# Products without a reader in seven waits of TensorE

**Trace summary.** One profiled execution on the slowest core, in us unless ns is written; L12 is line 12 of the kernel. 1 busy time (PEld: TensorE's weight loads), 2 busy tenths in 40 slices (PEclk: granted clock), 3 DMA queues, 4 the chain that ended last, 5 costly groups with the idle time before them and its releaser, 6 DMA issues.

```text
span 766.5 us, 11968 instructions
## 1 busy us (share of the span) xinstructions
PE 660.9 (86%) x4634; PEld 465.8 (61%) x4634; DVE 471.5 (62%) x1372; ACT 293.0 (38%) x534; POOL 131.8 (17%) x145
## 2 busy tenths in 40 slices
PE   4589999899685798599999964996699999999997
PEld 2577767476443555355666643575477767767776
DVE  5456778328699656547686568536862585674632
ACT  2347767425021354232222320732523344343431
POOL 4300001005041100201000001400242042241510
PEclk9658999999987899799999986899789999999999
DMA  4730004220000001300011002200000200300000
GB/s 132 164 78 2 1 2 155 97 123 1 0 1 0 1 0 29 136 1 1 2 41 42 1 1 69 69 2 1 0 2 1 110 1 1 111 1 1 2 15 14
DMA packets 12008, 27.07 MB, mean 35 GB/s; under 512 B 816, under 2 KB 10288, under 8 KB 10800
## 3 DMA queue, kind: packets, MB, share of 16 engines
q1 hardware_dynamic: 11808, 26.17, 10.7%
q10 hardware_dynamic: 144, 0.13, 0.1%
HBM read 19.38 MB, written 0.52 MB: 26 GB/s over the span
## 4 chain that ended last, share of the span: by engine, by line
PE 52%; DVE 16%; ACT 2%; issue 1%; POOL 1%; DVEq 0%; ACTq 0%
PE bank L875 52%; DVE V L1335 3%; POOL RS L609 1%; DVE arena L1811 1%; DVE W_scratch L1943 1%; DVE V L1625 1%; DVE XN L1625 1%; DVE arena L1905 1%; DVE st L1328 1%; DVE base L1961 1%; DVE hidden L1796 0%; DVE XN L1335 0%; DVE st L1616 0%; ACT L823 0%; DVE mv L1331 0%
## 5 line engine op out<-in xcount | busy, mean ns | idle before, releaser
L712 ACT ACTIVATE hidden<-bank,small 128x512 f32<-128x512 f32 x154 | 105.6, 687 | 129.2 <-PE bank L875 129.2
L875 PEld LDWEIGHTS bank<-arena,hidden 128*128 128x128 f32 x1024 | 119.5, 194 | 10.4 <-issue 9.1
L875 PE MATMUL bank<-arena 128*128 128x512 f32 (+1 forms) x288 | 123.5, 571 | 1.9 <-DVE arena L1905 1.2
L609 POOL TENSOR_TENSOR RS<-VE,mhalf 128x4 f32<-128x4 f32 (+1 forms) x24 | 28.0, 1166 | 543.0 <-DVE VE L1621 291.9
L875 PE MATMUL bank<-arena,hidden 128*128 128x128 f32 x1024 | 120.1, 277 | 0.0
L875 PE MATMUL bank<-XT,W_scratch 128*128 128x512 f32 x200 | 98.1, 628 | 0.0
L1943 DVE SCALAR_TENSOR_TENSOR W_scratch<-bank,comb,W_scratch 128x128 f32<-128x128 f32 x128 | 36.0, 344 | 79.8 <-PE bank L875 79.7
L875 PEld LDWEIGHTS bank<-arena 128*128 128x128 f32 (+1 forms) x288 | 50.3, 187 | 53.2 <-issue 47.8
L875 PEld LDWEIGHTS bank<-W_scratch,hidden 128*128 128x128 f32 x560 | 66.6, 192 | 20.2 <-issue 12.9
L875 PE MATMUL bank<-W_scratch,hidden 128*128 128x128 f32 x560 | 69.2, 277 | 7.1 <-DVE hidden L1796 4.1
L875 PEld LDWEIGHTS bank<-XT,W_scratch 128*128 128x128 f32 x200 | 37.3, 201 | 37.0 <-issue 32.1
(11 more groups left out here) (237 smaller groups left out, 993.0 us busy)
## 6 DMA issues: line engine op xcount, KB each, us to landing
arena<-w_dram SPq DMA_DIRECT2D x4, 2048.0 KB, 7.9
W_scratch<-w_dram SPq DMA_DIRECT2D x1, 3072.0 KB, 10.1
q<-hidden SPq DMA_DIRECT2D x12, 128.0 KB
W_scratch<-w_dram SPq DMA_DIRECT2D x1, 1536.0 KB, 6.7
k<-W_scratch SPq DMA_DIRECT2D x12, 128.0 KB
q<-W_scratch SPq DMA_DIRECT2D x12, 128.0 KB
W_scratch<-w_dram SPq DMA_DIRECT2D x1, 1344.0 KB, 9.5
small<-small_dram SPq DMA_DIRECT2D x1, 1319.5 KB, 14.4
```

The costliest lines, as they stand in the source:

```text
L609: pool.tensor_tensor(RS[:, 0:n], VE[:, 0:n], mhalf[:, 0:n], ALU.pow).then_inc(rstd_ready, 1)
L712: act.activation(dst, src, func, **kw).then_inc(act_drained, 1)
L875: return pe.matmul(dst, lhsT, rhs, start=start, stop=stop, is_transpose=turn or None, skip_group_check=True)
```

**Timings so far.**

- time before, median of 3 runs: 769.33 us (768.16 to 772.72)
- profiled execution: 768.26 us, span 766.5 us
- busy, share of the span: PE 86%, PEld 61%, DVE 62%, ACT 38%, POOL 17%
- chain that ended last: PE 52%, DVE 16%, ACT 2%, issue 1%, POOL 1%
- TensorE clock granted, mean: 0.919

**Task.**

```python
x = x + tanh(g_xattn[0]) * relative_attention(norm(x), ctx)      # att0: 16 heads, skewed relative bias
x = x + tanh(g_ffn[0]) * top1_moe(norm(x))                       # ffn0: 2 experts and a shared one
x = x + tanh(g_xattn[1]) * attention_over_heads(norm(x), ctx)    # att1: per token, 16 heads x 16 heads
x = x + tanh(g_ffn[1]) * top2_moe(norm(x))                       # ffn1: 6 experts and a shared one
x = x + tanh(g_xattn[2]) * mlstm(norm(x), ctx)                   # att2: gates, decay rows, 4 heads
x = x + tanh(g_ffn[2]) * top2_moe(norm(x))                       # ffn2: 8 experts
x = x + tanh(g_xattn[3]) * retention(norm(x), ctx)               # att3: 16 heads, gate, projection
x = x + tanh(g_ffn[3]) * four_top2_moe_layers(norm(x))           # moe0 to moe3: 4 experts each
```

**Modification.** Ahead of seven steps, TensorE multiplies the identity by the transposed context (128x128 by 128x512, float32) two to seven times into the bank that the step uses next. Nothing reads these products; the step's own first product starts the bank anew. They wait only for that bank to be drained, and stand ahead of the step's own wait.

```diff
+AWAKE = {("hx", "ffn1", 0): 2,
+         ("v0", "att1", 1): 6,
+         ("cols", "att2", 1): 7,
+         ("px", "att3", 0): 3,
+         ("head", "moe0", 0): 7,
+         ("lg", "moe1", 0): 2,
+         ("head", "moe0", 1): 3}
+LATE = {"hx": ("a", "xt"), "hl": ("d", "logits"), "v0": ("s", "out"), "cols": ("d", "cols"), "px": ("a", "yt"),
+        "head": ("a", "xh"), "lg": ("d", "logits"), "hg": ("d", "gates"), "pl": ("d", "proj")}
...
+            def awake(turn, n):
+
+                b_ = bank(turn)
+                for _ in range(n):
+                    mm(b_, ident, CT[:, 0, :], start=True, stop=True)
+
...
             for part, name, hf in steps:
                 at = {k[2:]: v for k, v in turns.items() if k[:2] == (name, hf)}
+                if (part, name, hf) in AWAKE:
+                    awake(at[LATE[part]], AWAKE[part, name, hf])
```

**Forecast.** The prediction took TensorE to bound the end in the touched stretches, by its clock as much as its work. Seven waits summed to 18 us; two thirds, 12 us, gave 757 us, range 750 to 765.

**After the run.** Faster: a run takes 1.0% less time than it did.

The kernel takes 762.69 us (median of 6 runs, 760.11 to 766.70) against 770.77 us before (6 runs, 768.16 to 772.72): 8.1 us less, a ratio of 0.9897 with a 95% interval of 0.9860 to 0.9934. The kernel before ran 40 more times beside the experiments, with medians of 769.41 and 769.47 us; against these the change takes 6.7 to 6.8 us less.

A forecast was written before the change was run, and what follows sets the result against it.

The forecast's parts named there:

- They should delay nothing: At the waits: thirty added products, about 0.9 us each at full clock, fit inside, as 6.3 us in 8.2 us.
- The forecast's way to a loss: Products at low clock overrun the three long waits by 3.7, 3.5, 2.7 us: 780 us; slower by over 1%, chance 0.04.
- The three terms that counted: Gains on the chain forecast at the second wait (v0), att2.1 and moe0.1: 2.4, 4.5 and 3.5 us.
- the four terms for the work behind ffn1.0 hx, att3.0 px, moe0.0 head and moe1.0 lg: Forecast gains on the chain if the clock held: 1.2, 3, 1.9 and 1.5 us.
- the 18 us: Sum of the gains at all seven waits if every clock held, counting only work on the chain.
- the forecast's own table: The prediction's table of the seven waits, from which it took the gain at each, counting only work on the chain.
- Most waits should keep it and not all: Clock at the waits: idle cut to some 2 to 3 us; it had held over 3.02 us, fallen after 2.92.

**Why the prediction was right, and where its sum was off.**

The forecast was 757 us, 12 us less, in a range of 750 to 765; measured were 762.69 us, 8.1 us less than the six runs of before beside it, and 6.7 to 6.8 us less than the medians of 40 more runs of before (769.41 and 769.47 us). The direction, the mechanism and the range held; the size of the gain was put half as high again or more.

A wait is named here as in the diff, with the half behind the point: att1.1 v0 is the step v0 of att1 in the second half. A stretch is the time between the starts of two VectorE steps, mostly norms, that stand in the chain that ended last.

**Main cause.** The products keep TensorE's granted clock at its upper level of 2.4 GHz (1.00) through waits in or just behind which it fell to 1.2 GHz (0.50), and the real products behind run at full speed: the first six records behind v0 take 2.65 us instead of 5.05, the 64 records of y in moe0.1 7.39 instead of 9.02. Three of the seven waits hold nearly all of the gain. Products at att1.1 v0 (six), att2.1 cols (nine, where the change has seven) and moe0.1 head (three) alone gave 762.72 us against 769.47 (0.9908), as much as all seven. Thirty products of 8 columns at the same places gave 769.47 us against 769.41 (0.9998), so neither the added instructions nor their places matter. The Trainium skill, "TensorE: Matmul & The Clock Gate", Part 1 (The HAM clock gate), says of this clock that "the default state is throttled, and activity releases the throttle"; the traces agree, with a granted clock of 0.50 at the end of the idle wait of v0 before, and of 1.00 all through it with six full products.

**"They should delay nothing": right.** The forecast held that the products fit into the waits. The thirty took 28.6 us together (1.96, 5.32, 6.28, 2.74, 6.17, 3.42 and 2.74), and every wait still ended on the other engine, with 1.0 to 2.8 us of idle time left. The forecast's way to a loss was products at the low clock, 1.7 us each, that overrun their waits. Products at that clock were seen at moe1.0 lg alone, where two took 3.42 us and still fitted.

**The three terms that counted came out somewhat smaller.** Forecast 2.4 us at v0, measured 1.9 where the clock held and 0.7 where it fell at the first real products; 4.5 at cols, measured 3.6 to 3.7 (the slow rows themselves add up to 3.5, and the 1.0 us added for what stands between them did not come); 3.5 at moe0.1, measured 2.9. Together that is 8.4 us where all three hold, and less in an execution that loses one.

**The step that failed: the four terms for the work behind ffn1.0 hx, att3.0 px, moe0.0 head and moe1.0 lg.** As work on the chain it was put at 1.2, 3, 1.9 and 1.5 us, 7.6 of the 18 us (for px the forecast's own table gives 2.0 and not 3). The trace of the change gives 0.1 us at px, 0.46 at moe0.0 and nothing at the other two. At hx and px another engine set the time; at moe0.0 and moe1.0 the clock had fallen again before most of the products counted there ran:

- px of att3.0 took 0.66 us instead of 1.12, and pl behind it 1.60 instead of 2.07. Before, they did lie on the chain, by a hair: VectorE took pl's result until 460.35 us, and the norm for att3.1, next in its order, also waited for GpSimd, which had ended at 460.30. The chain before:

```profile
457.65 2.09 PE bank L875 x8
459.83 0.52 DVE W_scratch L1582
460.44 1.12 DVE XN L1625 x4
```

With pl faster, the second path sets the time: VectorE goes from its own products through the residual and the norm's sums to GpSimd and back, and needs nothing of px and pl for it. The norm began 1.01 us earlier, but 0.90 us of that had been won ahead of att2.1. The chain of the kernel after:

```profile
454.13 0.69 DVE arena L1588
454.82 1.04 DVE arena L1829 x4
...
458.32 1.02 POOL RS L619
...
459.43 1.13 DVE XN L1643 x4
```

- At hx the logits came 1.2 us earlier and found VectorE at another norm until 212.0 us, as before; the router's first step began 0.13 us earlier, and the first drain behind the router 0.3 us earlier (219.23 us instead of 219.52). In no kernel was that stretch shorter than the 32.80 us it had without products. In some it was 34.0 to 34.4 us, both with products at hx and without, because the clock then fell at the first products of y0.
- At moe0.0 the stretch won 0.46 us. Seven products held the clock for the first two turns only (0.66 and 0.70 us); the logits took 1.85 us as before. With nine, the logits took 1.03 us, but TensorE then waited 2.59 us for a table load and a drain of ScalarE, the clock fell as its work resumed, and the stretch was 0.25 us longer than before.
- At moe1.0 the logits took 1.05 us instead of 1.87, but px of att3.1 waits for VectorE and not for them. px and pl did set the time there, and the clock had fallen again when they ran (1.12 and 2.08 us). The stretch is 20.71 us before and after.

The forecast cut its 18 us by a third, for waits that lose the clock and for chains of VectorE. Both reasons were right and the cut was too small; uncut, the sum gives 751 us.

**"Most waits should keep it and not all": right, and it changes from execution to execution.** With the idle time that the change leaves, a wait comes out either way. With seven products at cols the row group behind took 2.93 us in the traced run of the change and 1.56 us in that of a kernel with the same seven, both after 2.02 us of idle time. Of twelve runs of that kernel, which had five of the seven waits, three came at 763.4 to 763.8 us and nine at 767.9 to 771.7. With nine products at cols alone and 0.30 us left, all seven runs came at 763.6 to 766.2 us, against 767.3 or more before. At v0, six products and 2.35 us of idle time kept the clock in the traced run of the change (2.65 us) and lost it in two other kernels (4.35 us each). The traced run of the change lost cols, which is worth 3.6, and is 1.3 us above the median. That the fastest of its six runs (760.11 and 760.52 us, with a mean clock of 0.949 against 0.943) held it is argued from their times and clocks; only one of the six has a trace. The same page and section of the Trainium skill say that the window in which the chip watches this activity runs freely and doesn't start anew with a kernel, so that the point of a change differs between runs; that the same work with the same idle time came out both ways fits this, but no run here shows that window.

**What to carry to other kernels.**

Before putting products without a reader into a wait, ask what the first real product behind it releases: they pay only where TensorE's own work sets the end for several microseconds after the wait (here v0, cols and moe0.1), and next to nothing where the next step waits for another engine's chain or table load, even where that chain ends only 0.05 us ahead of TensorE's own. Fill such a wait to its end, since a rest of 2.0 to 2.4 us made the gain a matter of chance here, and compare several executions, since one trace shows only one outcome. Faster products ahead of a slower engine lengthen TensorE's next wait, and the clock can be lost there instead.

**What the runs showed of the hardware that was not expected.**

- The clock also fell while TensorE worked without a pause. After the change it was granted 1.00 from 208 to 211 us, just behind the wait of hx, and 0.51 from 211 to 212 us, in products that had run since 210.69, right behind others that began at 209.77.
- It can stay full through a whole wait and fall only as work resumes: before, it was 1.00 from 203.9 to 208.4 us with TensorE idle, and 0.62 over the next 9 us. With all waits filled, it was 1.00 through 2.59 us of idle time up to 480.2 us, and 0.59 and 0.50 in the two microseconds from 480.
- The same three products with the same idle rest (1.94 and 1.91 us) held the clock at moe0.1 in one kernel, with 7.39 us for the 64 records behind, and not in another, with 9.04 us.
